# A graph network kernel: the order and the queues of its first five input requests

## What was changed

The first half of x becomes the first request on SP's queue. The two edge arrays leave that queue and become the first two on ScalarE's, in front of eps and the six vectors. Sizes, forms, destinations and semaphores stay.

```diff
         @block.sync
         def _(sp):
-            sp.dma_start(dst_i[0:ER, :], dst.rearrange("(p f) -> p f", p=ER)).then_inc(dst_in, 16)
-            sp.dma_start(src_i[0:ER, :], src.rearrange("(p f) -> p f", p=ER)).then_inc(src_in, 16)
             sp.dma_start(xs[:, 0:half, :], x[0:half * P, :].rearrange("(t p) d -> p t d", p=P)).then_inc(x_in, 16)
             sp.wait_ge(runs_asked, 1)
...
         @block.scalar
         def _(act):
 
+            act.dma_start(dst_i[0:ER, :], dst.rearrange("(p f) -> p f", p=ER)).then_inc(dst_in, 16)
+            act.dma_start(src_i[0:ER, :], src.rearrange("(p f) -> p f", p=ER)).then_inc(src_in, 16)
             act.dma_start(eps_in[:, :], eps.rearrange("(o d) -> o d", o=1).broadcast_to([P, 1])).then_inc(eps_in_s, 16)
             for r, (v, t) in enumerate(((b1, HT), (g1, HT), (be1, HT), (b2, DT), (g2, DT), (be2, DT))):
```

## What the kernel has to compute

```python
def gnn0(x, src, dst):                       # eps, W1 512x1024, W2 1024x512
    agg = segment_sum(x[src], dst, num_segments=N)
    h = (1.0 + eps) * x + agg
    h = relu(batch_norm(h @ W1 + b1, g1, be1))
    h = relu(batch_norm(h @ W2 + b2, g2, be2))
    return x + h

def gnn1(x, src, dst):                       # W1 512x256, W2 256x512
    h = relu(x @ W1 + b1) @ W2 + b2
    return h + segment_sum(h[dst], src, num_segments=N)

x = layernorm(x + gnn0(x, src, dst))
x = layernorm(x + gnn1(x, src, dst))
```

## Where the time went without the edit

| | |
|---|---|
| time, median of 3 runs | 255.32 us (255.29 to 255.9) |
| the profiled execution | 256.05 us |
| its span in the trace | 254.2 us |
| TensorE busy | 234.5 us, 92% |
| VectorE busy | 151.4 us, 60% |
| ScalarE busy | 123.3 us, 49% |
| GpSimd busy | 88.6 us, 35% |
| granted TensorE clock, mean | 0.976 |
| share of the chain that ended last | PE 78%, DVE 9%, ACT 6%, DMA 5% |

### Its profile

How to read it: one execution, slowest core, us unless ns; L and a number is a source line. 1 busy time by engine, 2 the same in 40 slices (tenths; PEclk the granted TensorE clock), 3 DMA queues, 4 the chain that set the end, 5 groups by cost and what they waited for, 6 DMA issues and landing times.

```text
span 254.2 us, 3842 instructions
## 1 busy us (share of the span) xinstructions
PE 234.5 (92%) x1463; PEld 201.6 (79%) x1463; DVE 151.4 (60%) x364; ACT 123.3 (49%) x217; POOL 88.6 (35%) x76
## 2 busy tenths in 40 slices
PE   0838999999999999999999999999999899999990
PEld 0827997777888888888888888888889897888970
DVE  1679799873965443444444245351606979946384
ACT  0635674664767076554555304050403669215484
POOL 5500000004910007465656302113086398751120
PEclk9985899999999999999999999999999999999998
DMA  3488500000067401111000294000009700000324
GB/s 106 149 251 230 127 3 0 4 0 5 3 262 255 165 0 44 41 41 41 3 0 0 73 188 84 0 3 0 0 5 173 167 0 3 0 0 3 124 103 178
DMA packets 24450, 17.99 MB, mean 71 GB/s; under 512 B 14055, under 2 KB 19212, under 8 KB 24430
## 3 DMA queue, kind: packets, MB, share of 16 engines
q1 hardware_dynamic: 23924, 17.48, 25.2%
q0 software_dynamic: 160, 0.13, 0.2%
q10 hardware_dynamic: 346, 0.10, 0.2%
HBM read 8.51 MB, written 5.92 MB: 57 GB/s over the span
## 4 chain that ended last, share of the span: by engine, by line
PE 78%; DVE 9%; ACT 6%; DMA 5%; issue 1%; POOL 1%; SPq 0%; DVEq 0%
PE ps L1149 22%; PE ps L1132 22%; PE ps L1076 17%; PE ps L1201 9%; PE ps L1219 3%; DVE hot_s L754 2%; PE ps L1056 2%; ACT u L675 2%; DMA src_i<-in_src 2%; DMA pairs<-pair 2%; PE ps L1162 1%; DMA run<-pairs,start_i 1%; PE ps L1187 1%; PE ps L1027 1%; DVE hot_k L757 1%; DVE xl L729 1%
## 5 line engine op out<-in xcount | busy, mean ns | idle before, releaser
L843 DVE BATCH_NORM_STATS2 stats<-ps 128x6 f32<-128x500 f32 (+1 forms) x36 | 21.6, 599 | 49.2 <-PE ps L1132 25.3
L1076 PE MATMUL ps<-AT,xh 128*128 128x500 f32 (+2 forms) x120 | 43.4, 372 | 0.0
L1076 PE MATMUL ps<-AT,xl 128*128 128x500 f32 (+2 forms) x120 | 41.6, 357 | 0.0
L1132 PE MATMUL ps<-h0h,wh 128*128 128x500 f32 (+1 forms) x96 | 33.9, 353 | 0.0
L1132 PE MATMUL ps<-h0h,wl 128*128 128x500 f32 (+1 forms) x96 | 33.9, 353 | 0.0
L1132 PE MATMUL ps<-h0l,wh 128*128 128x500 f32 (+1 forms) x96 | 33.8, 352 | 0.0
L430 POOL TENSOR_TENSOR wl<-w1s,wh 128x512 fp32r<-128x512 f32 x8 | 10.1, 1294 | 47.6 <-ACT AT L505 47.6
L435 POOL TENSOR_TENSOR wl<-w2s,wh 128x512 fp32r<-128x512 f32 x8 | 11.1, 1381 | 43.9 <-ACT wh L607 43.9
L1076 PEld LDWEIGHTS ps<-AT,xl 128*128 128x128 f32 (+1 forms) x120 | 23.3, 194 | 2.7
L1076 PEld LDWEIGHTS ps<-AT,xh 128*128 128x128 f32 (+1 forms) x120 | 23.3, 194 | 2.7
L583 ACT ACTIVATE std<-mv,epsc 128x1 f32<-128x1 f32 x12 | 3.5, 295 | 44.8 <-DVE mv L844 44.8
(11 more groups left out here) (139 smaller groups left out, 510.5 us busy)
## 6 DMA issues: line engine op xcount, KB each, us to landing
turns<-half_out SPq DMA_DIRECT2D x10, 320.0 KB, 2.2
out<-x SPq DMA_DIRECT2D x9, 256.0 KB
w1s<-in_L_gnn_W SPq DMA_DIRECT2D x4, 512.0 KB, 6.0
w2s<-in_L_gnn_W SPq DMA_DIRECT2D x8, 256.0 KB, 2.8
xs<-in_x SPq DMA_DIRECT2D x1, 1280.0 KB, 7.9
xs<-in_x SPq DMA_DIRECT2D x1, 1024.0 KB
lws<-in_L_gnn_W SPq DMA_DIRECT2D x1, 512.0 KB, 5.1
lw2s<-in_L_gnn_W SPq DMA_DIRECT2D x1, 512.0 KB, 3.8
```

What stands on the lines that cost most here:

```text
L843: link(nc.vector.bn_stats(stats[:, 6 * c:6 * c + 6], ps[:, zbank(t, c), 0:c1 - c0]))
L1076: last = mm(o, part[0:r, k, d * P:d * P + P], AT[0:r, k, c0:c1], start=(k == 0 and j == 0), stop=(k == NT - 1 and j == 1))
L1132: last = mm(ps[:, zbank(t, c), 0:c1 - c0], w[:, t, d * P:d * P + P], h[c][:, d, :], start=(d == 0 and j == 0), stop=(d == DT - 1 and j == 2))
```

## A guess before measuring

The prediction took a chain of transfers, not work, to bound the kernel. It summed 255.3 + 1.3 - 0.3 - 0.2 = 256.1 us, 8 times in 10 between 254.9 and 257.8.

## Measured

Change in run time: +0.66%.

| | before | after |
|---|---|---|
| time, median of 6 runs each | 255.39 us (255.22 to 255.9) | 257.36 us (256.82 to 257.65) |
| ratio, 95% interval | | 1.0066 (1.0046 to 1.0087) |
| the profiled execution, and its span | 256.05 us, 254.2 us | 257.65 us, 255.8 us |
| src landed | 5.44 us | 7.88 us |
| first gather starts | 10.10 us | 12.00 us |

The changed kernel is slower by 1.97 us between the medians and by 1.6 us between the two profiled spans.

A forecast was written before the change was run, and what follows sets the result against it.

The forecast's parts named there:

- A chain of transfers bounds the start: Before the one-hots: src 4.29 us, store of pairs 3.87, second gather 3.42; src's change at about 5.4 us passes on nearly fully.
- x requested sooner buys no time: First half of x, off the chain: requested about 0.8 us sooner, it gains slack and no time.
- src loses 1.3 us: On the DMA engines: about 16 array packets an engine each let one 83 ns packet of x pass; src lands 1.3 us later.
- eps and the vectors out of the way give 0.3 us back: At the array loads: eps and the small vectors now come behind the arrays, estimated to return 0.3 us.
- The store of the pairs, freed of x, gives 0.2 us back: At the store of the pairs: x clears the engines sooner, returning 0.2 us.
- The bad tail: At the array loads: x goes wholly in front, its 1.28 MB at 394 GB/s taking 3.2 us, for about 258 us.
- the bound of slower: At the total time: 256.1 us was called just over this bound; chances were faster 0.14, same 0.40, slower 0.46.

## Looking back

### Why the prediction was right in direction and range, and too small

The changed kernel took 257.36 us against 255.39; the forecast was 256.1, between 254.9 and 257.8. **The main cause: src, requested 0.6 us after x on the other queue, was held back by x. None of its rows moved before 5.4 us, by when 451 of the 656 packets of x's queue had been on the engines, and then they shared the engines with the rest of x. It landed at 7.88 us, x at 7.6; before, with both arrays ahead of x, src landed at 5.44.** With only 512 KB of x in front and nothing else changed for the arrays, src came at 5.75 and the kernel took 255.04 us, no slower than before.

- *A chain of transfers bounds the start, and what src loses goes to the end nearly in full.* Right. 2.44 us later at src became 1.90 at the first gather, 2.00 at the first one-hots, 1.6 at the end of the profiled span and 1.97 between the medians.
- *x requested sooner buys no time.* Right, and more than that: x landed 1.8 us earlier and TensorE began to turn it 2.0 us later, as that work stands behind matmuls that need the edge arrays.
- *src loses 1.3 us, since each of the arrays' 16 packets an engine lets one of x pass.* **This is the step that failed.** src lost 2.44 us net. The term assumes that src's packets have their turn from the start. They had not: in 4.0 to 5.4 us x's queue moved 274 packets and ScalarE's none, though dst was through and src long requested. Between dst's last completion at 3.86 us and src's first row at 5.47 lie 1.6 us, where before the rows followed without such a gap; src's rows then took 2.0 us, where the last of them had come 0.9 us after dst. With both arrays behind x on x's own queue none of their rows moved until 6.88 us, and src landed at 8.93.

  The taking of turns itself was not the error. With the queues exchanged 24 packets of src and 89 of x moved in the same half microsecond; turns on five engines would give 21 of src, by estimate. The number of packets an engine was also wrong: a request of 125 rows does not use all 16 engines. Behind x the changed kernel shows a stretch at a DMA share of 0.34, and it vanishes (0.02) when each array is brought as 112 and 13 rows. With the rows so spread src still landed at 7.69, 0.2 us behind x, and the kernel took 257.09 us, so this number is not what kept src from starting.

  The Trainium skill, page "DMA: Bandwidth & Descriptors", section "Why a DMA increments its semaphore by 16 and not by 1", says that a request runs on the largest number of engines up to 16 that divides its slowest dimension; for 125 rows that is 5, and 5 of 16 is 0.31. By that rule, the trace agrees: in 9.5 to 10.0 us of the changed kernel, with only the store of 125 rows moving, the share is 0.31. The same page, section "Queues, rings and completion order", says that an engine goes round robin between the queues that it has work for, a packet at a time. The 24 packets beside 89 agree with it; the 1.4 us in which only x moved are no counter-example if src's packets had not reached the engines, and no run here shows whether they had.
- *eps and the vectors out of the way give 0.3 us back.* Undersized where it could act, and of no use here. With the arrays on ScalarE's queue ahead of eps, and x requested at 2.0 or 3.5 us, src took 2.82 and 2.83 us in place of 4.29. How much of that is eps and the vectors and how much x, which was 0.3 us behind src in the kernel before, was not separated. In the changed kernel the wait behind x covers it.
- *The store of the pairs, freed of x, gives 0.2 us back.* Undersized: it gave 0.54 us. The store left the chain altogether, and the gather now waits for the window starts (2.44 late at src, 1.90 at the gather). Between the two profiled executions another 0.4 us came back that was not forecast, by a half-clock stretch of TensorE that ended only 1.1 us later for work 2.0 us later; the medians don't show it.
- *The bad tail: x goes wholly in front, about 258 us.* Nearer to what happened than the sum, and put down as the unlikely case. But not all of x went in front: 205 of the 656 packets were still to come when src started. src lost 2.44 us and not 3.2, 0.54 of it was given back before the gather, and so 257.36 us lies between the sum and the tail. That the range holds it is owed to this tail, not to the sum, which forecast 0.8 us and met 1.97.
- *256.1 us is just over the bound of slower.* No row gives such a bound: 256.1 is 0.3% above 255.3. The measured ratio, 1.0066 (1.0046 to 1.0087), is clear of 1 and below a 2% change.

Why does the same x, requested 0.3 us after src, do no such harm in the kernel before? It does part of it: the store of the pairs, requested at 5.91 while x was in flight, moved its first row at 8.35 and landed at 9.78, x at 9.4. Held back to 3.5 us, x let src land at 4.16 and held the store until 10.52 (256.18 us); at 2.0 us it held the store until 11.81 (257.28 us). So what changed is which of the two transfers of the chain meets x, and how long x has still to run.

Neither queue is favoured: with the queues exchanged, src on SP's and x on ScalarE's, src took 7.08 us and the kernel 258.01. Nor does ScalarE's queue cost anything by itself: with dst, src and x on it in the order of before, src was there by 4.2 us and the kernel took 255.84 us, a ratio of 1.0005 (0.9980 to 1.0030). Why the rows of a later small transfer start only when half or more of an earlier large one has moved is left open; the runs show that they do, not the mechanism.

### What to carry to other kernels

A second queue is no passing lane. Request a small transfer that a chain waits for ahead of a large one, on whichever queue; behind it, price it at the large one's remaining time, not at a share by packets from its request on. In these kernels it landed 0.2 to 1.5 us behind the large one. Then look at the next small transfer of the chain, since moving the large one only moves the collision, and cut the large one in two where its first bytes aren't needed at once.

### What the runs showed of the hardware

- A small transfer requested behind x landed just after it in each of these kernels: 0.3 us after (the changed kernel), 0.4 (all on SP's queue; and the store in the kernel before), 0.2 (queues exchanged; and arrays in two requests), 0.6 (src behind 512 KB), 0.8 and 0.9 (the store, with x requested at 3.5 and 2.0 us), 1.5 (the store, all on ScalarE's queue).
- It does not stand still until x is through. On another queue than x its first row moved when 340 of x's 640 rows had begun (queues exchanged), 412 (arrays in two requests), 459 (the changed kernel), 614 (the store in the kernel before) and 616 (the store, x at 3.5 us). On x's own queue it was 579 (dst, all on SP's queue).
- One request of 125 rows holds the DMA share at 0.31 while it moves alone (the store of the changed kernel, 9.5 to 10.0 us), and it brings five completion packets: 130 packets in all.
- A head start of 0.7 us was enough for src to escape x wholly: 2.82 us with x requested at 2.0, 2.83 with x at 3.5.
- The same x took 6.2 us when requested at 3.5 us and 8.9 when requested at 2.0, where from 8.5 to 10.0 us the share stood at only 0.31 to 0.33. src's rows had all moved by 3.8 us there, so the runs don't show what slowed x.
